# Two payload buffers for the routing groups, and the shared expert added to the rows on chip

## What was changed

`payload` and `slots` get a second copy, and the groups alternate between them; a group's rows are written once the scatter of the group two before it has landed. The shared expert's result stays in PSUM and VectorE adds it, times tanh(g_ffn), to `rows`; ScalarE's copy, the SBUF buffers and the 16 stores go away, and `shared_down(b)` waits for the addition of block b-1. All three copies of `token_sums` are now blanked whole. One expert fewer is in the early weight load, because the second payload copy takes arena space.

```diff
-EARLY = 15
+EARLY = 14
...
-        slots = sb("slots", [P, GB, DH], u32)
+        slots = sb("slots", [P, 2, GB, DH], u32)
...
+        pay = [win(arena, PAY_AT, [[ROW, GB], [1, ROW]]), payload[:, :, :]]
...
-            sp.dma_start(sums[T:S * SUM_ROWS, :].rearrange("(n p) c -> p n c", p=P),
-                         win(blank, 0, [[0, (S * SUM_ROWS - T) // P], [1, L]])).then_inc(blanks_stored, 16)
+            sp.dma_start(sums.rearrange("(n p) c -> p n c", p=P),
+                         win(blank, 0, [[0, S * SUM_ROWS // P], [1, L]])).then_inc(blanks_stored, 16)
             sp.dma_start(wgu[:, 0:EARLY * WGU_E], w_gu[:, 0:EARLY * WGU_E]).then_inc(early_in, 16)
-            sp.sem_inc(shared_free, 2)
-            def store_shared(g):
-                for b in range(GB):
-                    sp.wait_ge(sh_copied, g * GB + b + 1)
-                    sp.dma_start(sums[0:T, :].rearrange("(p n) c -> p n c", n=B)[:, bass.ds(g * GB + b, 1), :],
-                                 win(arena, SHOUT_AT + b % 2 * L, [[L, 1], [1, L]])).then_inc(sh_stored, 16)
-                    sp.wait_ge(sh_stored, g * (GB * 16) + (b + 1) * 16)
-                    sp.sem_inc(shared_free, 1)
-
-            for g in range(NG - 1):
-                store_shared(g)
-            store_shared(NG - 1)
-
+            sp.wait_ge(sh_ready, NG * GB)
+            sp.wait_ge(payload_free, NG)
             sp.dma_start(wd[:, WD_LAST * WD_E:E * WD_E], w_down[:, WD_LAST * WD_E:E * WD_E]).then_inc(late_in, 16)
...
-            pool.wait_ge(sh_stored, 16 * B)
...
-                def copy_shared(b):
-                    act.wait_ge(shared_free, g * GB + b + 1)
-                    act.wait_ge(sh_ready, g * GB + b + 1)
-                    nc.scalar.copy(win(arena, SHOUT_AT + b % 2 * L, [[1, L]]), bank[4][:, 0:L]).then_inc(sh_copied, 1)
...
-                    act.wait_ge(payload_free, g + 1)
+                    act.wait_ge(payload_free, max(1, g))
...
             act.wait_ge(tables_ready, 1)
+            act.wait_ge(payload_free, NG)
             act.dma_start(wd[:, WD_MID * WD_E:WD_LAST * WD_E],
                           w_down[:, WD_MID * WD_E:WD_LAST * WD_E]).then_inc(late_in, 16)
...
+                def add_shared(group_of, b):
+
+                    dve.wait_ge(sh_ready, group_of * GB + b + 1)
+                    r = rows[:, group_of * GB + b, :]
+                    nc.vector.scalar_tensor_tensor(r, bank[4][:, 0:L], gates[:, 1:2], r,
+                                                   ALU.mult, ALU.add).then_inc(sh_added, 1)
...
                 if attend:
                     products()
+                if route and g:
+                    add_shared(g - 1, GB - 1)
...
                     shared_times(1)
                     if not attend:
-                        describe_tiles(lambda: shared_times(2))
+                        describe_tiles(lambda: (add_shared(g, 0), shared_times(2)))
                 if attend:
                     times_q(1)
                     if route:
+                        add_shared(g, 0)
                         shared_times(2)
                     sum_pairs(1)
                 if route:
+                    add_shared(g, 1)
                     shared_times(3)
+                    add_shared(g, 2)
+                    if not attend:
+                        add_shared(g, 3)
...
                 def shared_down(b):
                     pe.wait_ge(sh_hT_copied, g * GB + b + 1)
                     if b:
-                        pe.wait_ge(sh_copied, g * GB + b)
+                        pe.wait_ge(sh_added, g * GB + b)
```

More of the change, by code:

```diff
@@ L47 @@
 WIDE_AT = TMP_AT + TMP_SIZE - 3 * P
-X2T_AT = TMP_AT + TMP_SIZE
+PAY_AT = TMP_AT + TMP_SIZE
+X2T_AT = PAY_AT + GB * ROW
 SILU_AT = X2T_AT + GB * L
@@ L51 @@
 HST_AT = HS_AT + SHM
-SHOUT_AT = HST_AT + 4 * P
-ROUTER_AT = SHOUT_AT + 2 * L
+ROUTER_AT = HST_AT + 4 * P
 assert ROUTER_AT + KC * E <= ARENA
@@ L166, in build @@
         mask_ready, rank_ready, slots_ready = sem("mask_ready"), sem("rank_ready"), sem("slots_ready")
-        scattered, payload_free, shared_free = sem("scattered"), sem("payload_free"), sem("shared_free")
+        scattered, payload_free = sem("scattered"), sem("payload_free")
         gate_ready, silu_ready, sh_h_ready = sem("gate_ready"), sem("silu_ready"), sem("sh_h_ready")
         sh_hT_ready, sh_hT_copied = sem("sh_hT_ready"), sem("sh_hT_copied")
-        sh_ready, sh_copied, sh_stored = sem("sh_ready"), sem("sh_copied"), sem("sh_stored")
+        sh_ready, sh_added = sem("sh_ready"), sem("sh_added")
         counts_ready, meta_ready, meta_spread, tables_ready = (
@@ L358, in _ @@
                         nc.gpsimd.indirect_dma_start(
-                            lists, bass.IndirectOffsetOnAxis(ap=slots[:, b, k:k + 1], axis=0),
-                            payload[:, b, :], None).then_inc(scattered, 16)
+                            lists, bass.IndirectOffsetOnAxis(ap=slots[:, g % 2, b, k:k + 1], axis=0),
+                            pay[g % 2][:, b, :], None).then_inc(scattered, 16)
                 pool.wait_ge(scattered, (g + 1) * (GB * TOPK * 16))
@@ L444, in group @@
                     act.wait_ge(norm_done, g + 1)
-                    act.wait_ge(payload_free, g + 1)
+                    act.wait_ge(payload_free, max(1, g))
                     act.sem_inc(held, 1)
                     for b in range(GB):
-                        last = nc.scalar.activation(payload[:, b, 0:L], rows[:, bass.ds(g * GB + b, 1), :],
+                        last = nc.scalar.activation(pay[g % 2][:, b, 0:L], rows[:, bass.ds(g * GB + b, 1), :],
                                                     ACT.Identity, bias=norm[:, 1, b:b + 1], scale=norm[:, 0, b:b + 1])
@@ L463, in group @@
                     act.wait_ge(logits_ready, g + 1)
-                    nc.scalar.activation(payload[:, :, SCORE_AT:ROW], win(bank[4], 0, [[E, GB], [1, E]]),
+                    nc.scalar.activation(pay[g % 2][:, :, SCORE_AT:ROW], win(bank[4], 0, [[E, GB], [1, E]]),
                                          ACT.Sigmoid).then_inc(scores_ready, 1)
@@ L473, in group @@
                             silu(b + 1)
-                        copy_shared(b)
             group(-1, True, False)
@@ L615, in shared_times @@
                                             bank[6][:, 0:SHM], ALU.mult).then_inc(sh_h_ready, 1)
+                def add_shared(group_of, b):
[3 more added lines that the diff above has]
+                                                   ALU.mult, ALU.add).then_inc(sh_added, 1)
                 def choose():
                     dve.wait_ge(scores_ready, g + 1)
-                    nc.vector.tensor_copy(payload[:, :, TOK_AT], tok_id[:, bass.ds(g * GB, GB)])
+                    nc.vector.tensor_copy(pay[g % 2][:, :, TOK_AT], tok_id[:, bass.ds(g * GB, GB)])
                     at = [TMP_AT]
@@ L631, in flat @@
                         return win(arena, o, [[step, n]])
-                    scores = payload[:, :, SCORE_AT:ROW]
+                    scores = pay[g % 2][:, :, SCORE_AT:ROW]
                     sfc = tmp(GB, E)
@@ L703, in place_rows @@
                                                  AX, ALU.add))
-                    nc.vector.tensor_copy(slots[:, :, 0:TOPK], win(arena, slot_f, [[TOPK, GB], [1, TOPK]])).then_inc(slots_ready, 1)
+                    nc.vector.tensor_copy(slots[:, g % 2, :, 0:TOPK], win(arena, slot_f, [[TOPK, GB], [1, TOPK]])).then_inc(slots_ready, 1)
                 if not route:
@@ L866, in _ @@
             more_blocks(dve, last, SURE, steps_end, steps_of_block)
+            dve.wait_ge(sh_added, NG * GB)
             for c in range(NG):
@@ L959, in group @@
                 if route:
-                    transpose_rows(lambda b, k: payload[:, b, k * P:(k + 1) * P],
+                    transpose_rows(lambda b, k: pay[g % 2][:, b, k * P:(k + 1) * P],
                                    x2_ready, lambda p: g * 2 + p + 1, 0, x2T_ready)
```

## The computation

```
x = x + tanh(g_xattn) * xattn(ctx, layernorm(x))
n = layernorm(x)
scores = sigmoid(n @ w_router)                    # 32 experts
idx = top 6 of (scores + bias) within the best 4 of 8 expert groups
routed = sum over idx of scores[idx] * (silu(n@gate_w[e]) * (n@up_w[e])) @ down_w[e]
shared = silu(n@sh_gate_w) * (n@sh_up_w) @ sh_down_w     # width 352, every row
x = x + tanh(g_ffn) * (routed + shared)
```

## Where the time went without the edit

| what | value |
|---|---|
| median of 3 runs (lowest to highest) | 627.01 us (623.39 to 627.03) |
| the profiled execution: its time, its span | 621.08 us, 619.0 us |
| busy: TensorE, VectorE, ScalarE, GpSimd | 469.5, 331.4, 204.0, 281.4 us |
| first scatter of groups 0, 1, 2, 3 starts at | 95.08, 151.94, 209.25, 265.99 us |
| from the last scatter of a group to its landing (groups 0, 1, 2) | 3.04, 2.73, 2.75 us |
| first tile's transposes start (second stage) | 314.21 us |
| stretch 314 to 583 us: TensorE busy, granted clock | 268.69 us, 0.99 |
| payload load of a tile, issue to landing, median | 2.6 us |
| token_sums<-blank, issue to landing | 34.3 us for 4480 KB |

### Profiler output for the unedited kernel

How to read it: one execution, slowest core, us unless ns; L and a number is a source line. 1 busy time by engine, 2 the same in 40 slices (tenths; PEclk the granted TensorE clock), 3 DMA queues, 4 the chain that set the end, 5 groups by cost and what they waited for, 6 DMA issues and landing times.

```text
span 619.0 us, 8968 instructions
## 1 busy us (share of the span) xinstructions
PE 469.5 (76%) x2271; PEld 358.6 (58%) x2271; DVE 331.4 (54%) x1169; ACT 204.0 (33%) x510; POOL 281.4 (45%) x243
## 2 busy tenths in 40 slices
PE   0365889959968981692069999999999999999900
PEld 0355766846756671471047777777777777777600
DVE  3798689578866931660024444444444444444327
ACT  2140632443335312220014444444444444444400
POOL 3600006711770374067106666666666666666620
PEclk9996989959996996686569999999999999999955
DMA  7999103300330134977636666666666666666478
GB/s 266 346 342 434 56 1 112 125 29 16 134 116 0 53 136 176 356 183 221 164 79 108 115 111 115 112 116 118 110 110 114 119 111 113 111 116 120 64 232 337
DMA packets 55756, 89.70 MB, mean 145 GB/s; under 512 B 6573, under 2 KB 49933, under 8 KB 55053
## 3 DMA queue, kind: packets, MB, share of 16 engines
q0 software_dynamic: 20160, 28.37, 26.5%
q1 hardware_dynamic: 35198, 49.87, 24.3%
q10 hardware_dynamic: 342, 10.81, 5.7%
HBM read 47.00 MB, written 42.03 MB: 144 GB/s over the span
## 4 chain that ended last, share of the span: by engine, by line
PE 51%; POOL 13%; DMA 13%; DVE 13%; issue 6%; ACT 2%; SPq 1%; POOLq 0%; DVEq 0%; ACTq 0%
PE bank L1027 21%; PE bank L1046 15%; POOL expert_lists L358 12%; DMA token_sums<-arena 6%; PE bank L1018 4%; PE bank L1037 4%; DVE arena L590 3%; DMA arena<-token_sums 2%; DMA arena<-toeplitz 2%; PE bank L965 2%; DVE work L603 2%; PE bank L909 2%; PE bank L921 1%; DMA expert_lists<-payload,slots 1%; PE bank L898 1%
## 5 line engine op out<-in xcount | busy, mean ns | idle before, releaser
L372 POOL DMA_INDIRECT token_sums<-work,dest x108 | 168.3, 1558 | 127.1 <-ACT work L505 103.5
L358 POOL DMA_INDIRECT expert_lists<-payload,slots x96 | 98.8, 1029 | 172.3 <-DVE slots L704 144.2
L1027 PE MATMUL bank<-wgu,work 128*128 x432 | 148.1, 466 | 0.1
L1046 PE MATMUL bank<-wd,work 88*128 x432 | 111.0, 379 | 0.0
L849 DVE TENSOR_TENSOR work<-work,bank 128x176 f32<-128x176 f32 x108 | 36.4, 337 | 121.7 <-ACT work L490 121.7
L1027 PEld LDWEIGHTS bank<-wgu,work 128*128 128x128 f32 x432 | 74.5, 192 | 24.0 <-issue 1.5
L831 DVE COPY work<-bank 128x256 f32<-128x256 f32 x108 | 45.8, 424 | 60.0 <-PE bank L1018 60.0
L1046 PEld LDWEIGHTS bank<-wd,work 88*128 88x128 f32 x432 | 73.3, 190 | 6.1 <-issue 0.2
L490 ACT ACTIVATE work<-bank 128x176 f32<-128x176 f32 x108 | 34.2, 317 | 126.6 <-PE bank L1027 126.6
L505 ACT ACTIVATE work<-bank,work 128x256 f32<-128x256 f32 x108 | 51.1, 473 | 53.6 <-DVE work L843 52.3
L1018 PE MATMUL bank<-ident,payload 128*128 128x128 f32 x216 | 42.1, 276 | 23.5 <-DMA payload<-expert_lists 23.5
(11 more groups left out here) (140 smaller groups left out, 512.1 us busy)
## 6 DMA issues: line engine op xcount, KB each, us to landing
payload<-expert_lists SPq DMA_DIRECT2D x108, 144.5 KB, 2.6
arena<-token_sums SPq DMA_DIRECT2D x12, 512.0 KB, 8.3
wgu<-w_gu ACTq DMA_DIRECT2D x1, 5984.0 KB
wgu<-w_gu SPq DMA_DIRECT2D x1, 5280.0 KB, 31.3
expert_lists<-blank SPq DMA_DIRECT2D x1, 4768.5 KB, 24.2
token_sums<-blank SPq DMA_DIRECT2D x1, 4480.0 KB, 34.3
wd<-w_down ACTq DMA_DIRECT2D x1, 3520.0 KB
arena<-toeplitz SPq DMA_DIRECT2D x1, 2048.0 KB, 11.3
```

What stands on the lines that cost most here:

```text
L358: nc.gpsimd.indirect_dma_start(lists, bass.IndirectOffsetOnAxis(ap=slots[:, b, k:k + 1], axis=0), payload[:, b, :], None).then_inc(scatter ...
L372: nc.gpsimd.indirect_dma_start(sums, bass.IndirectOffsetOnAxis(ap=dest[:, t % NPICK:t % NPICK + 1], axis=0), y_row(t), None, compute_op=AL ...
L1027: last = nc.tensor.matmul(bank[2 + t % 2][:, 0:2 * M], xT_half(t, k), wgu[:, bass.ds(e * WGU_E + k * 2 * M, 2 * M)], start=(k == 0), stop= ...
L1046: last = nc.tensor.matmul(bank[6 + t % 2][:, 0:L], hT_half(t, c), wd[:, bass.ds(e * WD_E + c * L, L)], start=(c == 0), stop=(c == 1))
```

## A guess before measuring

The prediction saw each group bound by a circle from scatter through landing, payload write, router and choice to the next scatter, 57.3 us a turn. Gains of 3.4 + 5.0 + 9 = 17.4 us took 627.0 to 610 us, range 603 to 620.

## On the chip

The edit saved 1.5% of the run time.

The changed kernel takes 615.95 us (median of 4, 615.44 to 616.19) against 625.96 us (median of 4, 623.39 to 627.03) for the kernel before: ratio 0.9845, 95% interval 0.981 to 0.988. The forecast was 610 us, 603 to 620.

What follows compares the result with a forecast made beforehand.

Steps and rivals of the forecast that it cites:

- With the second payload copy the wait for the scatter comes off, at most 4.3 us a middle turn: Middle groups: the second payload copy removes ScalarE's scatter wait; VectorE's 4.33 us wait for scores caps the gain at 4.3 us.
- Block 1's down projection waits for VectorE's addition, and the attention transposes behind it move back by 2.6 us a turn: Each turn: additions wait behind VectorE's 5.4 us of attention products, delaying transposes 2.6 us; a middle turn gains 1.7 us.
- The forecast also had blocks 2 and 3 wait: Shared expert's down projections: blocks 2 and 3 wait for the additions behind block 1's, within the 2.6 us delay.
- The three turns, forecast 8.4 us shorter: Group turns before the tile stage: two middle turns gain 3.4 us together, the last 5.0.
- The forecast's own other side: Handover costs 6 us a turn, weights hold the first tile; three turns lose 2 us each: 633 us; over 1% slower: 0.03.
- its other condition: Between the stages: the weights, not the scatter, hold the first tile where it is; part of the 633 us case.
- The last turn gains 5.0 us: Last group, no attention beside it: norm ready 7.6 us before the old payload write, less 2.6 for the handover.
- Between the stages 9 us: Stores go, the scatter gates the first tile at 304.0 instead of 314.21; 10 us less, weights take some back: 9.
- The tile stage and the larger blanking cost nothing: Tile stage stays at 269 us with TensorE busy; 2 MB more blanking ends before the first payload write needs it.

## Afterwards

### Why the prediction was right in time and wrong in its terms

The forecast was 17 us faster, to 610, in a range of 603 to 620. The measured gain is 10.0 us, to 615.95.

**Main cause.** Of the 10 us, 6.0 to 7.9 come from the end of the first stage, 2.0 to 2.5 lie ahead of the first scatter and stay open, and the middle turns gave nothing. From the third group's first scatter to the first tile of the second stage the changed kernel takes 99.0 us, where two traces of the kernel before have 105.0 and 106.9. There the last group's rows are written as soon as their norm is ready, no longer when the scatter has landed (its turn is 2.7 to 2.9 us shorter), and the four stores no longer hold SyncE before the first tile (3.3 to 5.1 us). The two middle turns, which the second payload copy should have shortened, are 117.2 us together against 114.2 and 116.7, because the handover of one PSUM bank between TensorE and VectorE takes the gain back. (Two traces of the kernel before are used here: a first, of a short execution, 621.08 us, and a second of 625.73 us.)

Each half of the change was run alone. The second copy of payload and slots alone gives 609.51 us against 622.90, 13.4 us: more than the whole change gives, though the intervals of the ratios just meet (0.9752 to 0.982, and 0.981 to 0.988). Its middle turns are 108.4 us together. The addition on chip alone gives 617.10 against 622.90, 5.8 us; its middle turns are 117.6. Together the halves should give 19 us by that sum, and about half is lost. From the third group's first scatter to the first tile the halves alone have 100.9 and 100.7 us, so each gains there by itself most of what both gain (99.0): 2 to 4 us of the sum are the same time counted twice. In the middle turns 5 to 8 us are lost, and that I put down to the handover. With the blocks' results in two PSUM banks in turn the middle turns are 109.7 us, all three turns are 54.7, 55.0 and 51.3 us in place of 56.6, 60.6 and 54.0, and the kernel took 608.08 us (ratio 0.9777, interval 0.9709 to 0.9844). Of these 10.2 us 6.9 were left at the first tile: the first scatter had come 1.7 us later, and the stretch from the last group's first scatter to the first tile was 1.6 us longer.

**"With the second payload copy the wait for the scatter comes off, at most 4.3 us a middle turn": right as a bound.** With the second payload alone the middle turns are 54.1 and 54.2 us in place of 56.9 and 57.3, so 2.7 and 3.1 us came off. VectorE then goes from its attention work to the scores without a pause.

**"Block 1's down projection waits for VectorE's addition, and the attention transposes behind it move back by 2.6 us a turn": the mechanism right, the size wrong, and this is the main miss.** From a group's first scatter to the next attention transposes it was 15.1, 15.1 and 13.6 us with the second payload alone and 17.0, 21.1 and 18.3 with the whole change: 1.9, 6.0 and 4.7 us later. (Before, it was 13.4 to 13.6. I take the 1.5 us more with the second payload alone for the scatter's earlier start against TensorE's queue; that was not tried.) The wait itself was as small as forecast, and it was the only one: TensorE waited for VectorE four times in the whole kernel, once a group, 8.3 us in all. The forecast also had blocks 2 and 3 wait; they did not. What the term left out is the clock. In the first turn TensorE waits 2.48 us for the addition of block 0 and runs on at full speed, a granted clock of 1.00: 1.9 us. In the second it waits 2.39 us, but its granted clock is then 0.84 and 0.76 in stretches of 10 us, where the kernel with two banks shows 1.00, and eight matmuls of the down projection took 3.75 us in place of 1.89, eight of gate and up 3.67 in place of 2.53. In the third, after 2.48 us, the down projection kept its speed (1.96 us) and gate and up took 3.90. The three turns, forecast 8.4 us shorter, are 2.3 us shorter than in the second trace of the kernel before and 0.3 longer than in the first. The forecast's own other side, 6 us a turn for the handover, was met in the second turn; its other condition, that the weights hold the first tile where it is, was not met.

**"The last turn gains 5.0 us": mis-sized.** It gained 2.7 to 2.9 us (56.7 and 56.9 to 54.0). The payload was written when the norm was there, as forecast, but the handover moved the norm back by about 4.7 us and not 2.6.

**"Between the stages 9 us": mis-sized, it was 3.3 to 5.1.** That the stores go and the scatter gates the start is right. From the start of the last scatter to the first tile the terms of the forecast give 8.9 us; it took 15.8, and 19.1 before. The term that failed is the landing: 3 us from the scatter's end, where the 2.7 to 3.0 us of the earlier groups count from its start; it took 12.1 us from its start, because the weight load shares the DMA engines with it. With that load held back until the last scatter had landed, the scatter landed within 2.6 us of its start. The page "DMA: Bandwidth & Descriptors" of the Trainium skill, section "Issuing engines are not separate DMA queues", states that transfers from all engines' queues run on the same 16 DMA engines; these runs agree (12.1 us against 2.6).

**"The tile stage and the larger blanking cost nothing": right.** 304.8 us before and 304.9 after from the first tile to the end. The blanking took 40.9 us to land in place of 34.3, and group 0's scatter did not start later.

**What was not forecast.** Group 0's first scatter came at 93.1 us after and at 95.1 and 95.6 before. In the traces of the four other kernels, which differ little up to there, it lies between 93.5 and 97.0, so I put it down to no part of the change; it stays open. And the kernel before was timed from 623.39 to 627.03 us, the changed one within 0.8 us. One scatter of 3.59 us in place of 0.96 to 1.6 explains 2.6 us of a turn in the second trace. But a second payload copy does not do away with the spread: the kernel with two banks has it too and was timed from 605.10 to 613.10 us. The cause of the spread stays open.

Against the second trace of the kernel before the terms add up: 17.4 forecast, less 6.1 in the turns (8.4 to 2.3) and 3.9 between the stages (9 to 5.1), plus 2.5 at group 0's scatter, is 9.9 us; the medians are 10.0 apart. Against the first, a short execution, the same sum gives 5.0, and the two traced executions are 5.0 apart. So the time lay in the range because the range was wide: both terms were too large, by 10 us together against the second trace, and 2.5 us that were not forecast made up for a part of it.

### What to carry to other kernels

A result that stays in PSUM for another engine to add saves the copy, but it couples the two engines; here, beside a second payload copy, it made the kernel slower than the copy and stores did (615.95 against 609.51 us, from two sets of runs; ratios to the kernel before 0.9845 and 0.9786). Two banks in turn took that back: 608.08 us, which is not clear of 609.51, so here the saved copy itself was worth little. Price such a handover with the clock that TensorE had in the traces after a wait, not only with the wait. A buffer is worth doubling when its release closes a circle that no engine fills: the second-latest wait in each turn bounds the gain (4.33 us here, of which 2.7 and 3.1 came).

A small transfer that gates the next stage should not start behind a large load: the last of 24 scatters landed in 2.6 us without one and in 12.1 with one. Holding the whole load back is no remedy: that kernel took 661.70 us.

### What the runs showed that I had not expected

- In the changed kernel the down projection after a wait of 2.39 us took twice as long (3.75 us in place of 1.89), and the matmuls behind it were slow too (3.67 for 2.53, 1.06 for 0.60): 3.5 us more, beyond the wait. A wait of 2.48 us in the turn before had no such effect.
- Doubling the payload alone let the weight load start at 229.35 us, before group 2's last scatter (233.27) had landed. That scatter then took 26.5 us to land, and the last turn was 57.8 us where the kernel with two banks has 51.3. There the load started at 232.90 us, also before the last scatter of group 2 (234.59), and that scatter was held too: its queue still moved packets 13 us later. But in the trace it was done by 249.5 us, before the next group's slots were written (254.88), so GpSimd waited for the slots and not for the landing:

```profile
255.87 0.96 POOL L348 DMA_INDIRECT expert_lists<-payload,slots  x1 [20.32 <-DVE slots L695]
```

- Issued together after the last scatter, the late weights held the first tile for 58 us, 20 us of it at 350 GB/s and 30 at 145 GB/s with a DMA share of 0.66. In the changed kernel they start at 241.4 us and are in by about 299.7, before the last scatter lands (305.6) and 10 us before the first tile (309.3). The DMA view of the changed kernel from 299.7 to 309.2 us has no packet of 8 KB or more, and `q10`, the queue that moved 5.83 MB of weights from 243 to 258 us, has one packet left:

```profile
DMA packets 566, 1.32 MB, mean 139 GB/s; under 512 B 147, under 2 KB 324, under 8 KB 566
...
q0 software_dynamic: 372, 1.12, 35.3%
...
q10 hardware_dynamic: 1, 0.00, 0.0%
```

`q0` is the scatters' queue. So the weight load bounds the boundary of the stages only through the scatter that it delays. A load on 128 partitions was not tried.
